# The products of zeros ahead of the first K, split between the two halves of TensorE's array

## The chip, the cores and the metric

The kernel runs on all 8 cores of one Trainium2 chip, each core with one batch element of its own and with no exchange between cores. The metric is device time in microseconds of the slowest core. Cores 0 to 3 are one die, cores 4 to 7 the other.

## The reference, cut to what matters

Attention with rotary embedding, a residual and a layer norm, then a product with an FP8-rounded weight, a residual and a layer norm. Each core has S = 2048 rows of D = 1024, with H = 16 heads of 64.

```python
xq = (x @ wq_w.T + wq_b).reshape(bs, seq_len, H, HD)
xk = (x @ wk_w.T + wk_b).reshape(bs, seq_len, H, HD)
xv = (x @ wv_w.T + wv_b).reshape(bs, seq_len, H, HD)
xq = _apply_rope(xq, cos, sin)
xk = _apply_rope(xk, cos, sin)
scores = jnp.einsum('bhqd,bhkd->bhqk', q, k) / np.sqrt(HD)
attn = jax.nn.softmax(scores.astype(jnp.float32), axis=-1)
out = jnp.einsum('bhqk,bhkd->bhqd', attn, v)
...
x = _layernorm(x + attention(x, ...), axis=-1)
x = _layernorm(x + ffn(x, weight, bias), axis=-1)   # x and weight rounded to e4m3
```

The products of zeros that this case is about are no part of what is computed: nothing reads their results.

## The kernel before

Attention goes by pairs of heads p (8 of them) and by blocks of 256 queries c (8), 64 blocks (p, c) in all. A block has 8 steps of 256 keys. A step n is: `scores(n)` on TensorE (8 matmuls of 256 columns, L576: the two heads of the pair sit in rows 0 to 63 and 64 to 127 of the array, and write two different banks of PSUM), the exponential on ScalarE (L684, into one of four buffers of `PT`), and `pv(n)` on TensorE (16 matmuls of 65 columns, L597). TensorE's order is written out in one loop over m, two steps for each m; between them lie the jobs in `FILL`: K, Q and V projections of later pairs (L518, L528), and near the end the products with the FP8 weight (L538) and the transposes ahead of them (L553). VectorE applies bias and rotation (`rope_unit`, L803 to L818), normalises blocks, and makes the layer norms.

The opening is a chain. TensorE's first real work is job `k` of columns 0 to 255 (L506, 8 matmuls of 256 columns), which waits for the weights `wk` and the first block of `xT`. It is followed by job `q` (L506 too), which waits for `wq`. Each result goes through ScalarE (L667) and the four operations of `rope_unit`, and `scores(0)` waits for both. Behind `scores(0)` come the second `k` and `q` (L506) and the first V (L528, 32 matmuls of 128 columns), then `scores(1)`.

Ahead of the first K, TensorE waits only for VectorE's memset of `PT[:, 3, 0:512]` to zero, and then runs `turn_over(36)`: 36 matmuls of 128 rows and 512 columns, zeros on zeros, into `ps_pv` (L607). Between the job `q` and `scores(0)` it runs `turn_over(6)`, six more. In `scores(0)` slot 0 of `ps_sc` is written; `ps_pv` is first written by `pv(0)`.

Of the kernel before, what the change touches and what calls it, by code (L numbers as in the profile page):

```python
# [256 lines left out]
def build_nc():  # L257
# [22 lines left out]
    def sb(name, shape, dt=F32, offset=None):  # L280
        size = int(np.prod(shape[1:])) * {F32: 4, BF16: 2, F8: 1}[dt]
        if offset is None:
            offset = top[0]
            top[0] += (size + 31) // 32 * 32
        return nc.alloc_sbuf_tensor_at(name, list(shape), dt, offset=offset)
# [20 lines left out]
    PT = sb("PT", (128, 4, 1024), BF16)  # L306
# [23 lines left out]
    with ExitStack() as ctx:  # L330
        ps_sc = ctx.enter_context(nc.psum_tensor("ps_sc", [128, 3, 1024], F32))
        ps_pv = ctx.enter_context(nc.psum_tensor("ps_pv", [128, 512], F32))
# [160 lines left out]
        def _(e):  # L493
# [49 lines left out]
            def transposes(t):  # L543
                e.wait_ge(yq_ok, t + 1)
                e.wait_ge(eye8_ok, 1)
                if t < TAIL:
                    e.wait_ge(exp_done, 2 * T_AT[t])
                else:
                    e.wait_ge(exp_done, NSTEP + t - TAIL - 2)
                for half in range(2):  # L550
                    for m in range(4):
                        ct = 4 * half + m
                        i = e.matmul(ps_sc[:, t_slot(t), ct * 128:(ct + 1) * 128],  # L553
                                     yq8[:, t % 2, ct * 128:(ct + 1) * 128], eye8[:], start=True, stop=True)
                    i.then_inc(t_mm, 1)

            def scores(n):
                b, sub = step(n)
                p, c = BLOCKS[b]
                if n >= 2:  # L560
                    e.wait_ge(exp_done, n - 1 if n < NOPEN + 2 else n - 2)
                if n == NOPEN + 2:
                    e.wait_ge(nrm, NRM_READ[2])
                for t, m in T_AT.items():
                    if n == 2 * m + 2:
                        e.wait_ge(t_dve, t + 1)
                        e.wait_ge(t_act, t + 1)
                if sub == 0:
                    e.wait_ge(rope, 4 * (q_unit(p, c) + 1))
                if K_NEW[k_unit(p, sub)] == n:  # L570
                    e.wait_ge(rope, 4 * (k_unit(p, sub) + 1))
                for k in range(2):
                    kt = 2 * sub + k
                    for half in range(2):
                        r0 = half * 64
                        i = e.matmul(ps_sc[:, slot(n), half * 512 + k * 256:half * 512 + k * 256 + 256],  # L576
                                     kT[r0:r0 + 64, p % 4, kt * 128:(kt + 1) * 128],
                                     qT[r0:r0 + 64, QPLACE[p, c // 2] % 8, (c % 2) * 256:(c % 2) * 256 + 256],
                                     start=True, stop=True, tile_position=(r0, 0))
                i.then_inc(sc_done, 1)  # L580

            def pv(n):
                b, sub = step(n)
                p, c = BLOCKS[b]
                e.wait_ge(exp_done, n + 1)
                if n == 0:
                    e.wait_ge(ones_ok, 1)
                if sub == 0 and b >= 3:
                    e.wait_ge(nrm, NRM_READ[b - 1 if b > 3 else 0])
                if V_NEW[JIDX["V", p, sub // 2]] == n:  # L590
                    evicted(e, JIDX["V", p, sub // 2])
                for k in range(2):
                    kt = 2 * sub + k
                    for half in range(2):
                        for t in range(2):
                            a = 65 * (2 * half + t)
                            i = e.matmul(acc_of(b)[:, a:a + 65],  # L597
                                         PT[:, n % 4, half * 512 + k * 256 + t * 128:half * 512 + k * 256 + (t + 1) * 128],
                                         va[:, p % 4, kt, half * 65:half * 65 + 65],
                                         start=(kt == 0 and a == 0), stop=(kt == NT - 1 and a == 195),  # L600
                                         skip_group_check=True)
                i.then_inc(pv_done, 1)

            def turn_over(count):

                for _ in range(count):
                    e.matmul(ps_pv[:, 0:512], PT[:, 3, 0:128], PT[:, 3, 0:512], start=True, stop=True)  # L607

            e.wait_ge(zeros_ok, 1)
            turn_over(36)  # L610
            for m in range(-1, NPER + 1):
                fill = FILL.get(m, ())
                if m == 0:
                    turn_over(6)
                    scores(0)
                    for j, lo, hi in fill:
                        job_part(j, lo, hi)
                    fill = ()
                    scores(1)
                elif 0 < m < NPER:  # L620
                    scores(2 * m)
                    scores(2 * m + 1)
                for t, at_m in T_AT.items():
                    if at_m == m:
                        transposes(t)
                if m >= 1 and m not in JOB_FIRST:
                    pv(2 * m - 2)
                    pv(2 * m - 1)
                for j, lo, hi in fill:
                    job_part(j, lo, hi)  # L630
                if m in JOB_FIRST:
                    pv(2 * m - 2)
                    pv(2 * m - 1)
# [105 lines left out]
        def _(e):  # L739
# [3 lines left out]
            def evac(j):  # L743
# [3 lines left out]
                e.wait_ge(job_mm, j + 1)  # L747
                if kind in "KQ":
                    _, p, c = job
                    u = UNIT[job]  # L750
                    e.wait_ge(rope, 4 * (u - 2) + 2)
                    bias_s = bk_s if kind == "K" else bq_s
                    e.tensor_scalar_add(raw[:, u % 2, :], ps, bias_s[:, p:p + 1]).then_inc(dve_out, 1)  # L753
                elif kind == "V":
                    _, p, v = job
                    if p < 2:
                        e.wait_ge(ld_bv0, 16)
                    else:
                        e.wait_ge(ld_bvr, 16)
                    if p >= 4:  # L760
                        e.wait_ge(pv_done, 8 * (FINAL_B[p - 4] + 1))
                    e.wait_ge(ones_ok, 1)
                    dst = va.ap()[:, p % 4, 4 * v:4 * v + 4, :].rearrange("p t (h d) -> p t h d", d=65)[:, :, :, 0:64]
                    bv = bv_s.ap()[:, p * 128:(p + 1) * 128].rearrange("p (o h d) -> p o h d", o=1, d=64)
                    e.tensor_add(dst, ps.rearrange("p (t h d) -> p t h d", t=4, d=64),  # L765
                                 bv.to_broadcast([128, 4, 2, 64])).then_inc(dve_out, 1)
                else:

                    _, t, c2 = job  # L770
                    cols = slice(c2 * 512, (c2 + 1) * 512)
                    if t < TAIL:
                        if t >= 4:
                            e.wait_ge(st_out[t % 4], 16 * (t // 4))
                        e.scalar_tensor_tensor(zf[:, t % 4, cols], xr[:, t, cols], rstd[:, t % 4:t % 4 + 1], ps,  # L775
                                               ALU.mult, ALU.add).then_inc(dve_out, 1)
                    else:
                        e.wait_ge(z_sum, t - TAIL + 1)
                        e.tensor_add(zf[:, t % 4, cols], zf[:, t % 4, cols], ps).then_inc(dve_out, 1)
# [245 lines left out]
```

## Time and profile before

| | |
|---|---|
| median of 3 runs | 601.3 us (601.22 to 602.3) |
| profiled execution, its own time | 601.16 us |
| its span, slowest core (core 6) | 599.6 us |
| spans of the cores | 596.2 to 599.6 us |
| TensorE matmul busy | 557.8 us (93%) |
| ScalarE busy | 519.5 us (87%) |
| VectorE busy | 380.2 us (63%) |
| mean granted clock of TensorE | 0.980 on core 6, 0.989 on core 1 |

The span runs from the first to the last instruction of a core; the time has 1.6 us more. All times inside the profile count from the span's start. A row of the timeline merges like instructions that follow each other on one engine, so its second number is the time from the start of the first to the end of the last. The granted clock that the profile lists starts at 1.00 for the first microseconds although the matmuls there run at half speed; their own spacing is what tells the speed there.

### The profile page before, as it was taken

How to read it: one execution, taken by the hardware profiler on the slowest of the kernel's cores; microseconds unless marked ns; L12 is line 12 of the kernel's file. 1: busy time of each engine (PE TensorE's matmuls, PEld its weight loads, DVE VectorE, ACT ScalarE, POOL GpSimd, SP SyncE). 2: the span in 40 equal slices, each digit the busy share in tenths (PEclk: the TensorE clock that was granted, in tenths of full speed). 3: DMA queues.
4: the chain of work that ended last, by engine and by line, in shares of the span. 5: the costliest groups of instructions: out<-in, count | busy, mean ns of one | idle time of the engine just before them, and what ended most of it. 6: DMA issues, size and time to landing. Idle time of an engine off the chain costs nothing.

```text
span 599.6 us, 22131 instructions; the slowest of 8 cores (596.2 to 599.6 us)
## 1 busy us (share of the span) xinstructions
PE 557.8 (93%) x8122; PEld 359.1 (60%) x8122; DVE 380.2 (63%) x892; ACT 519.5 (87%) x596; POOL 36.9 (6%) x64
## 2 busy tenths in 40 slices
PE   7688999999999999999999999799999998897964
PEld 3455567577567667677666775455555655554631
DVE  0333756666766666678667776746876676666466
ACT  1377899999999999999999999889999998999944
POOL 9001000001000000001000000001001000100000
PEclk9999999999999999999999999899999998999888
DMA  7999914002201300402200000023402620532253
GB/s 125 171 251 276 282 45 90 3 3 41 51 3 20 73 3 5 88 21 54 37 21 20 20 3 3 1 38 58 120 38 37 143 37 37 130 84 74 107 106 142
DMA packets 14023, 42.88 MB, mean 72 GB/s; under 512 B 1952, under 2 KB 2080, under 8 KB 12896
## 3 DMA queue, kind: packets, MB, share of 16 engines
q0 software_dynamic: 8304, 28.05, 23.3%
q1 hardware_dynamic: 5616, 13.41, 6.8%
q8 instruction: 70, 1.15, 0.8%
q14 instruction: 33, 0.27, 0.1%
HBM read 43.56 MB, written 8.39 MB: 87 GB/s over the span
## 4 chain that ended last, share of the span: by engine, by line
PE 81%; DVE 7%; issue 5%; ACT 4%; DMA 2%; DVEq 0%; ACTq 0%; POOL 0%; POOLq 0%
PE ps_sc L576 21%; PE ps_pv L597 20%; PE ps_j L518 18%; PE ps_j L528 10%; PE ps_j L538 8%; ACT PT L684 3%; DMA xT<-xTc 2%; PE ps_sc L553 1%; DVE bn L860 1%; DVE bn L861 1%; DVE yq L872 1%; PE ps_sc L597 1%; DVE on_s L831 0%; DVE t L806 0%; DVE zf L783 0%
## 5 line engine op out<-in xcount | busy, mean ns | idle before, releaser
L684 ACT ACTIVATE PT<-ps_sc 128x1024 bf16<-128x1024 f32 x512 | 497.0, 1023 | 39.8 <-PE ps_sc L576 25.4
L597 PEld LDWEIGHTS ps_pv<-va,PT 128*128 128x128 bf16 x3968 | 147.0, 98 | 56.1 <-issue 40.2
L597 PE MATMUL ps_pv<-va,PT 128*128 128x65 bf16 x3968 | 169.6, 195 | 4.8 <-DVE on_s L831 2.5
L576 PE MATMUL ps_sc<-qT,kT 64*128 64x256 bf16 x2048 | 161.4, 274 | 11.5 <-ACT PT L684 5.1
L576 PEld LDWEIGHTS ps_sc<-qT,kT 64*128 64x128 bf16 x2048 | 79.2, 94 | 71.7 <-issue 55.7
L528 PE MATMUL ps_j<-wv,xT 128*128 128x128 bf16 x1024 | 67.2, 219 | 1.8 <-ACT raw L667 1.1
L518 PE MATMUL ps_j<-xT,wq 128*128 128x512 bf16 x248 | 63.4, 379 | 1.8 <-ACT raw L667 1.4
L518 PE MATMUL ps_j<-xT,wk 128*128 128x512 bf16 x248 | 63.4, 380 | 0.2
L528 PEld LDWEIGHTS ps_j<-wv,xT 128*128 128x128 bf16 x1024 | 57.7, 98 | 8.8 <-issue 8.2
L538 PE MATMUL ps_j<-wfq,yqT 128*128 128x512 bf16 x232 | 61.1, 387 | 0.1
L803 DVE TENSOR_TENSOR t<-raw,tab_s 128x512 bf16<-128x512 bf16 (+1 forms) x66 | 27.6, 417 | 50.6 <-ACT raw L667 36.5
L775 DVE SCALAR_TENSOR_TENSOR zf<-xr,rstd,ps_j 128x512 f32<-128x512 f32 x28 | 20.9, 747 | 34.3 <-PE ps_j L538 34.2
L765 DVE TENSOR_TENSOR va<-ps_j,bv_s 128x512 bf16<-128x512 f32 x32 | 22.2, 694 | 30.6 <-PE ps_j L528 18.4
L835 DVE TENSOR_TENSOR xr<-xr,on_s 128x256 f32<-128x256 f32 x64 | 27.2, 425 | 11.4 <-DVE on_s L831 11.4
L518 PEld LDWEIGHTS ps_j<-xT,wq 128*128 128x128 bf16 x248 | 19.8, 97 | 24.2 <-issue 8.3
L518 PEld LDWEIGHTS ps_j<-xT,wk 128*128 128x128 bf16 x248 | 19.8, 97 | 22.0 <-issue 6.3
L753 DVE TENSOR_SCALAR raw<-ps_j,bq_s 128x512 bf16<-128x512 f32 x28 | 21.0, 750 | 16.0 <-PE ps_j L518 16.0
L538 PEld LDWEIGHTS ps_j<-wfq,yqT 128*128 128x128 bf16 x232 | 19.1, 99 | 19.3 <-issue 5.1
L831 DVE TENSOR_TENSOR on_s<-ps_pv,rc_s 128x256 f32<-128x256 f32 x62 | 26.4, 425 | 6.5
L753 DVE TENSOR_SCALAR raw<-ps_j,bk_s 128x512 bf16<-128x512 f32 x28 | 21.0, 750 | 14.3 <-PE ps_j L518 14.3
L806 DVE STREAM_SHUFFLE t<-t 128x256 f32<-128x256 f32 (+1 forms) x66 | 28.6, 434 | 1.0 <-issue 0.4
L479 POOL DMA_DIRECT2D zf<-bfrep x14 | 12.2, 874 | 257.0 <-DVE zf L775 257.0
(73 smaller groups left out, 330.3 us busy)
## 6 DMA issues: line engine op xcount, KB each, us to landing
xr<-x POOLq DMA_DIRECT2D x8, 1024.0 KB, 48.8
zf<-bfrep POOLq DMA_DIRECT2D x16, 512.0 KB, 5.9
out<-zf SPq DMA_DIRECT2D x15, 512.0 KB, 3.0
xT<-xTc POOLq DMA_DIRECT2D x8, 512.0 KB, 22.5
wst<-wfh SPq DMA_DIRECT2D x16, 256.0 KB, 2.7
wk<-wkg POOLq DMA_DIRECT2D x8, 256.0 KB, 4.2
wq<-wqg POOLq DMA_DIRECT2D x8, 256.0 KB, 6.2
wv<-wvg POOLq DMA_DIRECT2D x8, 256.0 KB, 4.9
```

The costliest lines, as they stand in the source:

```text
L518: i = e.matmul(ps, w[:, cc, :], xT[:, 2 * c:2 * c + 2, cc, :], start=(cc == 0), stop=(cc == NC - 1))
L528: i = e.matmul(ps[:, k * 128:(k + 1) * 128], xT[:, 2 * v + k // 2, cc, (k % 2) * 128:(k % 2 + 1) * 128], wv[:, p % 2, cc, :], start=(m == ...
L538: i = e.matmul(ps, yqT[:, t % 2, cc, :], wfq[:, cc, c2 * 512:(c2 + 1) * 512], start=(cc == 0), stop=(cc == NC - 1))
L576: i = e.matmul(ps_sc[:, slot(n), half * 512 + k * 256:half * 512 + k * 256 + 256], kT[r0:r0 + 64, p % 4, kt * 128:(kt + 1) * 128], qT[r0:r ...
L597: i = e.matmul(acc_of(b)[:, a:a + 65], PT[:, n % 4, half * 512 + k * 256 + t * 128:half * 512 + k * 256 + (t + 1) * 128], va[:, p % 4, kt, ...
L684: e.activation(PT[:, n % 4, :], ps_sc[:, slot(n), :], AF.Exp, bias=SHIFT, scale=0.125).then_inc(exp_done, 1)
L753: e.tensor_scalar_add(raw[:, u % 2, :], ps, bias_s[:, p:p + 1]).then_inc(dve_out, 1)
L765: e.tensor_add(dst, ps.rearrange("p (t h d) -> p t h d", t=4, d=64), bv.to_broadcast([128, 4, 2, 64])).then_inc(dve_out, 1)
L803: e.tensor_mul(t1[:, 0:w], raw[:, u % 2, 0:w], tab[:, c, 0, at0:at0 + w]).then_inc(rope, 1)
L806: e.stream_shuffle(t3[:, 0:w].bitcast(F32), t2[:, 0:w].bitcast(F32), mask=SWAP).then_inc(rope, 1)
L831: e.tensor_mul(on, acc[:, :, :, 0:64], rc.to_broadcast([128, 2, 2, 64])).then_inc(nrm, 1)
L835: e.tensor_add(xsl, xsl, on).then_inc(nrm, 1)
```

## The change

`turn_over` issues other products. One count is now 14 matmuls in place of one: a product of 512 columns in the lower half of the array (rows 64 to 127), eight of 64 columns in the upper half (rows 0 to 63), one of 256 columns in the lower half, and four of 64 in the upper. The lower half writes columns 512 to 1023 of slot 0 of `ps_sc`, the upper half columns 0 to 511, another bank. The first call goes from 36 to 12 counts, the second from 6 to 1. Operands are still the zeros in `PT[:, 3]`.

```diff
+            def upper(width, count):
+                for k in range(count):
+                    e.matmul(ps_sc[:, 0, width * k:width * k + width], PT[0:64, 3, 0:128], PT[0:64, 3, 0:width],
+                             start=True, stop=True, tile_position=(0, 0))
+
+            def lower(width, count):
+                for k in range(count):
+                    e.matmul(ps_sc[:, 0, 512 + width * k:512 + width * k + width], PT[64:128, 3, 0:128],
+                             PT[64:128, 3, 0:width], start=True, stop=True, tile_position=(64, 0))
+
             def turn_over(count):
                 for _ in range(count):
-                    e.matmul(ps_pv[:, 0:512], PT[:, 3, 0:128], PT[:, 3, 0:512], start=True, stop=True)
+                    lower(512, 1)
+                    upper(64, 8)
+                    lower(256, 1)
+                    upper(64, 4)
 
             e.wait_ge(zeros_ok, 1)
-            turn_over(36)
+            turn_over(12)
...
                 if m == 0:
-                    turn_over(6)
+                    turn_over(1)
```

## Rows read from the trace of the kernel before

**Rows 1.** The page, part 1: TensorE's busy time, share and instructions.

```profile
PE 557.8 (93%) x8122; PEld 359.1 (60%) x8122; DVE 380.2 (63%) x892; ACT 519.5 (87%) x596; POOL 36.9 (6%) x64
```

**Rows 2.** Chain of work that ended last, core 6: start us, us, what.

```profile
2.25 10.42 DMA xT<-xTc
```

**Rows 3.** Timeline of core 6, opening: start us, us, engine line operation [idle before].

```profile
1.91 9.59 PE L607 MATMUL ps_pv<-PT 128*128 128x512 bf16 x36 [1.91 <-DVE PT L741]
...
2.29 0.15 PEld L607 LDWEIGHTS ps_pv<-PT 128*128 128x128 bf16 x1 [0.28 <-issue]
...
2.71 0.15 PEld L607 LDWEIGHTS ps_pv<-PT 128*128 128x128 bf16 x1 [0.28 <-issue]
...
12.80 1.03 PE L506 MATMUL ps_j<-xT,wk 128*128 128x256 bf16 x8 [1.30 <-DMA xT<-xTc]
...
14.24 1.03 PE L506 MATMUL ps_sc<-xT,wq 128*128 128x256 bf16 x8 [0.41 <-DMA wq<-wqg]
...
15.11 1.46 PE L607 MATMUL ps_pv<-PT 128*128 128x512 bf16 x6
...
17.70 0.39 PE L576 MATMUL ps_sc<-qT,kT 64*128 64x256 bf16 x4 [1.13 <-DVE qT L818]
...
18.02 1.05 PE L506 MATMUL ps_sc<-xT,wk 128*128 128x256 bf16 x8
...
18.91 1.04 PE L506 MATMUL ps_j<-xT,wq 128*128 128x256 bf16 x8
...
21.03 1.95 PE L528 MATMUL ps_j<-wv,xT 128*128 128x128 bf16 x32 [1.09 <-ACT raw L667]
```

**Rows 4.** Timeline of core 6: two steps' products of 65 columns, following each other.

```profile
24.91 0.41 PE L597 MATMUL ps_pv<-va,PT 128*128 128x65 bf16 x8
25.16 0.41 PE L597 MATMUL ps_sc<-va,PT 128*128 128x65 bf16 x8
```

**Rows 5.** Timeline of core 3, TensorE in the opening.

```profile
1.91 9.37 PE L607 MATMUL ps_pv<-PT 128*128 128x512 bf16 x36 [1.91 <-DVE PT L741]
13.29 1.03 PE L506 MATMUL ps_j<-xT,wk 128*128 128x256 bf16 x8 [2.01 <-DMA xT<-xTc]
14.83 1.65 PE L506 MATMUL ps_sc<-xT,wq 128*128 128x256 bf16 x8 [0.51 <-DMA wq<-wqg]
16.27 2.57 PE L607 MATMUL ps_pv<-PT 128*128 128x512 bf16 x6
18.87 0.39 PE L576 MATMUL ps_sc<-qT,kT 64*128 64x256 bf16 x4
```

**Rows 6.** Busy times by stretch, core 3: the number after POOL's is the granted clock.

```profile
15.00:16.00 1.00, 1.00 (x7) 0.74 (x6) 0.75 (x4) 0.00 (x0) 0.29 (x1) 0.55 1.03 131
```

**Rows 7.** Timeline of core 7, TensorE in the opening.

```profile
1.91 10.50 PE L607 MATMUL ps_pv<-PT 128*128 128x512 bf16 x36 [1.91 <-DVE PT L741]
13.28 1.03 PE L506 MATMUL ps_j<-xT,wk 128*128 128x256 bf16 x8 [0.88 <-DMA xT<-xTc]
```

**Rows 8.** Timeline of core 6 in a stretch at half clock.

```profile
377.11 0.87 PE L597 MATMUL ps_pv<-va,PT 128*128 128x65 bf16 x16 [1.33 <-DVE on_s L831]
377.91 1.03 PE L576 MATMUL ps_sc<-qT,kT 64*128 64x256 bf16 x8
```

**Rows 9.** Timelines of cores 0, 0, 3 and 6: first scores, and a Q job.

```profile
17.14 0.39 PE L576 MATMUL ps_sc<-qT,kT 64*128 64x256 bf16 x4 [1.10 <-DVE qT L818]
...
99.14 1.02 PE L518 MATMUL ps_j<-xT,wq 128*128 128x512 bf16 x4
...
100.12 1.02 PE L518 MATMUL ps_j<-xT,wq 128*128 128x512 bf16 x4
...
99.32 1.02 PE L518 MATMUL ps_j<-xT,wq 128*128 128x512 bf16 x4
```

**Rows 10.** Busy times by stretch, core 6, late (the granted clock as before).

```profile
370.00:380.00 10.00, 8.49 (x128) 5.40 (x124) 7.46 (x20) 9.06 (x11) 0.00 (x0) 0.87 0.01 2
550.00:560.00 10.00, 8.38 (x113) 5.38 (x110) 5.95 (x12) 9.22 (x16) 0.00 (x0) 0.83 0.13 54
```

## The prediction

> **What bounds the kernel.** I read the page first, then the cores, then the chain that ended last, then the timeline of the opening on every core, and last the stretches in which the granted clock fell. TensorE is busy 93% of the span [rows 1]: later work of this kernel has little room in which to catch up. But the zeros stand ahead of all that. The chain shows that up to 12.8 us the kernel waits for a transfer: the first block of xT is on its way from 2.25 us for 10.42 us [rows 2], and the first K product starts at 12.80 [rows 3]. The zeros end at 1.91 + 9.59 = 11.50, so 1.30 us of idle time lies between; on core 3 it is 2.01 [rows 5], on core 7 0.88 [rows 7]. Nothing reads the zeros, so how long they take is worth nothing by itself, as long as they end before the transfer does. What they do is to keep TensorE at work, and that sets its clock. Here the reader is to look at spacing: at the start the weight loads come 0.42 to 0.43 us apart [rows 3], half of full speed (1.2 GHz of 2.4). A product of 256 columns at full speed costs 0.11 us (8 from 18.02 to 18.91 [rows 3]), so one of 512 costs 0.216. The last one in a row shows some 0.16 us more (the 8 from 18.91 take 1.04).
>
> When the clock rose follows from the lengths. On core 6, 36 x 0.216 + 0.16 = 7.94 us would be full speed throughout; the row has 9.59; the difference of 1.65, over 0.211 for each slow one, is 7.8 slow products, 3.3 us. The same sum gives 2.9 us on core 3 (9.37) and 5.2 us on core 7 (10.50) [rows 3, 5, 7].
>
> **The first call.** It removes 36 x 512 = 18,432 columns and adds 12 x 768 in each half of the array, the same number in all. If the halves run side by side the stream is half as long. That they can is in the scores: four products of 256 columns in alternate halves take 0.39 us [rows 3], which is two in a row (2 x 0.11 + 0.17), while four in a row would be 0.61. All of those have one length; a long one beside eight short ones no row shows. The bounds: side by side, a group is the longer of lower (0.324) and upper. The nearest row to a short one is the product of 65 columns with its own weight load, 8 in 0.25 us, 0.031 each [rows 4], so 12 take 0.375. One after the other, a group is 0.324 + 0.375 = 0.70. At half clock the short one is (377.91 - 377.11) / 16 = 0.050 [rows 8], 0.60 a group, and the lower half takes 768 / 512 x 0.427 = 0.64: 0.65. I take side by side, as the scores are the row nearest in kind: same halves, same two banks.
>
> The Trainium skill, in TensorEngine Tiling (Array Packing), Key Properties, says that tiles of the array operate independently, which would give this sum. Against it stands the Trainium skill's TensorE: Matmul & The Clock Gate, Part 3, The mechanism: matmuls both start and end strictly in program order. Taken at its word a short product would have to outlast the long one issued before it, which leads to the second rival below.
>
> On core 6 the slow part (3.3 us) then holds 5.1 groups, and the other 6.9 take 2.6 us: the zeros end near 8.0 in place of 11.5. On core 7: 8 groups slow, 4 in 1.5, end near 8.8. If the clock never rose in them, 12 x 0.65 = 7.8, end near 9.9. So TensorE now idles 3 to 5.5 us ahead of the first K, where it idled 0.9 to 2.0.
>
> **What that does to the clock.** Core 3 shows how little is needed: after 2.01 us idle, a K job and 0.51 us idle, the granted clock in the stretch from 15 to 16 us is 0.55 [rows 5, 6], the lower of its two levels, and its q job takes 1.65 us where the K job took 1.03. Cores 6 and 7, with 1.30 and 0.88 us ahead of K, kept theirs [rows 3, 7]. With 3 to 5.5 us I expect it to fall on every core by the K or q job. A K job of 8 products costs 8 x (0.214 - 0.111) = 0.82 more at half clock. On core 6 the K job then ends its stream at 14.5, 0.27 later than the q job started (that one waited 0.41 for wq, which hides the rest); with the q job's own 0.82 this is 1.1. If the clock is back 2.9 us after dense work starts, as core 3 showed at the very start, part of q is fast and it is 0.75. I take 0.9.
>
> **The second call** goes from 6 products (1.46 us [rows 3]) to one group, 0.4 to 0.65 us. Scores(0) waits for the rotation anyway, 1.13 us after the zeros are through, so this gains nothing. But the cover is gone: the idle time ahead of scores(0) goes from 1.13 to about 2 us, the size that was part of core 3's fall, right after a weak stretch. Next in line are scores(0), k and q again, and V. A fall there costs 2 x 0.82 = 1.6 us, and 0.2 for the scores (8 of 256 columns at half clock take 1.03 [rows 8]); were V slow too, 32 x 0.053 = 1.7 more. On which cores it falls depends on chance, but the time is that of the slowest of eight, four of which lie within 1 us, so I count it: 1.6.
>
> **What is given back.** Core 0 starts its scores at 17.14 and core 3 at 18.87, 1.73 apart; at the Q job near 99 us they are 0.98 apart, and core 6, 1.17 ahead of core 3 at the scores, is 0.80 ahead [rows 3, 5, 9]. So a late start is partly absorbed for a core that was early, 0.4 at core 6, and not for a late one. I subtract 0.4 of 2.5.
>
> Sum: 0.9 + 1.6 - 0.4 = +2.1 us, on an execution of 601.16 (599.6 of span and 1.6 around it), which the median of 601.3 agrees with: 603.3.
>
> **Rivals.**
> - One fall alone: the clock is back by scores(0) and stays. +0.9 to 1.1 less up to 0.4: 602.1. For it: K, q and the zeros are 3.5 us in one piece by then. Chance 17%.
> - The halves run one after the other, short products held until the long one ends. 12 groups have the old number of columns and 144 x 0.004 = 0.6 us more; the zeros end near 12.1 on core 6 and 13.0 on core 7, still ahead of K at 12.80 and 13.28. Nothing moves but the idle time ahead of scores(0): 601.4. This is the time that the rule of ends in program order, from the Trainium skill's page named above, would give. For it: no row shows unequal lengths. Chance 13%.
> - Side by side, but the clock holds all the same, as if the idle time did not count: 601.3. Against it: core 3. Chance 9%.
> - The slow clock lasts through V and beyond, because zeros in half-height products do not raise it: 0.9 + 0.2 + 1.6 + 1.7 and the next K: +4 to 5, about 605.5. Chance 12%.
> - Faster: the work is now shifted against the moments at which the late falls of the clock happen. On core 6 two stretches late in the span stand at 0.87 and 0.83 [rows 10], 1.3 and 1.7 us of full clock each. If one such fall is missed on each of the four late cores, and the opening costs under 0.5, it gains 1.2: 600.0. Two things must meet, and it decides only if the shift at the opening is under about 1 us. Chance 8%.
> - The forecast has the remaining 41%.
>
> **Range and chances.** What 0.2% (1.2 us) and less does, a measurement of this kernel can't tell from nothing. The forecast by itself runs from 602.4 (fall in k or q alone) to 604.6 (V partly slow). With the rivals at about no change, and part of the long one, the range is 600.9 to 605.4; below it lies the faster case and above it half of the long slow one. Slower by over 0.2%: the forecast nearly whole, the long slow clock, and a little of the single fall: 55%. Within: 36%. Faster: 9%.
>
> **What would show it.** The timeline of the opening: 12 groups that end near 8 to 9 us (side by side) or past 12 (in turn); idle time ahead of the first L506 of 3 to 5.5 us; the first L506 rows at up to 1.9 us in place of 1.03; the gap ahead of the first L576 near 2 us; the second pair of L506 rows and the V row (1.95 before) longer or not; the start of the first scores, 17.70 before, 0.8 to 1.1 later; at 99 us, 2 us later. The forecast is wrong if the short products wait for the long ones, if the clock outlives the idle time, or if late falls of the clock change by more than the opening does.

## The result and the profile of the changed kernel

The changed kernel takes 604.05 us (median of 5 runs, 602.41 to 604.96) where the kernel before took 601.22 on the same chip (5 runs, 600.45 to 602.3). The ratio is 1.0045, with a 95% interval from 1.0027 to 1.0062: slower by 1.6 to 3.7 us. The forecast was 603.3. Some executions of the experiments below fell into a slower state of the chip (631 to 667 us); every ratio and mean here leaves them out.

The page, part 1: TensorE has 140 more products, 42 fewer in the old form and 182 in the new one, and is 2.1 us less busy [rows 1], each on the slowest core of its profile.

```profile
PE 555.7 (92%) x8262; PEld 361.7 (60%) x8262; DVE 380.0 (63%) x892; ACT 519.0 (86%) x596; POOL 36.8 (6%) x64
```

The view of the cores: span, and mean granted clock. Two cores, 0 and 7, stand 2 to 5 us above the others and have the lowest clock.

```profile
core 0: 602.5 us, clock 0.972
...
core 3: 598.3 us, clock 0.980
core 4: 597.4 us, clock 0.985
...
core 7: 602.4 us, clock 0.971
```

The timeline of TensorE's opening on core 0, one of the two slowest (start us, us, engine, line and operation, idle time before). It answers to [rows 3].

```profile
2.50 0.63 PE L613 MATMUL ps_sc<-PT 64*128 64x512 bf16 x1
...
3.14 0.63 PE L613 MATMUL ps_sc<-PT 64*128 64x512 bf16 x1
...
5.06 0.38 PE L613 MATMUL ps_sc<-PT 64*128 64x512 bf16 x1
5.09 0.36 PE L607 MATMUL ps_sc<-PT 64*128 64x64 bf16 x7
...
5.39 0.38 PE L613 MATMUL ps_sc<-PT 64*128 64x512 bf16 x1
...
13.59 1.86 PE L506 MATMUL ps_j<-xT,wk 128*128 128x256 bf16 x8 [5.89 <-DMA xT<-xTc]
15.25 1.91 PE L506 MATMUL ps_sc<-xT,wq 128*128 128x256 bf16 x8
...
19.55 0.61 PE L576 MATMUL ps_sc<-qT,kT 64*128 64x256 bf16 x4 [1.64 <-DVE qT L834]
20.09 1.89 PE L506 MATMUL ps_sc<-xT,wk 128*128 128x256 bf16 x8
21.77 1.91 PE L506 MATMUL ps_j<-xT,wq 128*128 128x256 bf16 x8
...
24.77 3.57 PE L528 MATMUL ps_j<-wv,xT 128*128 128x128 bf16 x32 [1.09 <-ACT raw L683]
```

Four things are to be seen. A group of 14 products starts 0.33 us after the one before it at full clock (5.06 to 5.39) and 0.64 after it at half clock (2.50 to 3.14): the two halves run side by side. TensorE then idles 5.89 us ahead of the first K, which waits for xT as before. K and q take 1.86 and 1.91 where they took 1.03 [rows 3]. And on this core the clock stays low through the second k and q and the whole of V, 3.57 us in place of 1.95.

The same view of core 4, one of three cores (2, 4 and 5) that have their clock back at the first scores and lose it in the second k, and of core 3, one of three (1, 3 and 6) that have it back by the first scores and keep it:

```profile
12.97 1.86 PE L506 MATMUL ps_j<-xT,wk 128*128 128x256 bf16 x8 [4.96 <-DMA xT<-xTc]
...
18.74 0.39 PE L576 MATMUL ps_sc<-qT,kT 64*128 64x256 bf16 x4 [1.94 <-DVE qT L834]
19.06 1.58 PE L506 MATMUL ps_sc<-xT,wk 128*128 128x256 bf16 x8
20.44 1.92 PE L506 MATMUL ps_j<-xT,wq 128*128 128x256 bf16 x8
...
23.44 1.95 PE L528 MATMUL ps_j<-wv,xT 128*128 128x128 bf16 x32 [1.09 <-ACT raw L683]
```

```profile
13.15 1.86 PE L506 MATMUL ps_j<-xT,wk 128*128 128x256 bf16 x8 [4.48 <-DMA xT<-xTc]
...
19.11 0.39 PE L576 MATMUL ps_sc<-qT,kT 64*128 64x256 bf16 x4 [1.64 <-DVE qT L834]
19.44 1.05 PE L506 MATMUL ps_sc<-xT,wk 128*128 128x256 bf16 x8
...
22.45 1.95 PE L528 MATMUL ps_j<-wv,xT 128*128 128x128 bf16 x32 [1.09 <-ACT raw L683]
```

The busy times by stretch of core 0: the number after POOL's is the granted clock. It falls while TensorE does nothing, ahead of K, and is low again, or still, at V; by 30 us it is on its way up.

```profile
10.00:12.00 2.00, 0.00 (x0) 0.00 (x0) 0.00 (x0) 0.00 (x0) 2.00 (x6) 0.97 1.06 160
12.00:13.00 1.00, 0.00 (x0) 0.00 (x0) 0.00 (x0) 0.00 (x0) 1.00 (x4) 0.50 0.91 136
...
26.00:28.00 2.00, 2.00 (x21) 2.00 (x20) 0.00 (x0) 0.00 (x0) 0.00 (x0) 0.50 0.96 133
28.00:30.00 2.00, 1.20 (x12) 0.52 (x9) 0.69 (x1) 1.01 (x2) 0.00 (x0) 0.76 1.07 176
```

A Q job that starts at 99.14 on core 0 of the kernel before [rows 9] starts at 104.30 there now. Over the eight cores it moves from 99.48 to 101.71 on average, and from 100.12 to 104.50 on the latest core.

One more row had no counterpart. The transfers of core 0 between 9 and 13 us hold one packet of 0.02 MB (16 KB) of a queue of instructions (queue: packets, MB, share of 16 engines). On the eight cores it starts at 9.7 to 10.9 us; the kernel before has its first such packet at 25.3 to 27.4 us.

```profile
q8 instruction: 1, 0.02, 1.4%
```

### The profile page after: what moved, and what is told of

Read it like the earlier page. It is cut to its first block, busy times and chain, and to the rows that moved or that the text cites. A ratio compares the mean times of both kernels' runs of the same rounds, so it can differ in the third digit from the quotient of the medians.

```text
span 602.5 us, 22411 instructions; the slowest of 8 cores (597.4 to 602.5 us)
## 1 busy us (share of the span) xinstructions
PE 555.7 (92%) x8262; PEld 361.7 (60%) x8262; DVE 380.0 (63%) x892; ACT 519.0 (86%) x596; POOL 36.8 (6%) x64
## 4 chain that ended last, share of the span: by engine, by line
PE 80%; DVE 7%; issue 6%; ACT 4%; DMA 2%; DVEq 0%; ACTq 0%; POOL 0%; POOLq 0%
PE ps_sc L576 21%; PE ps_pv L597 20%; PE ps_j L518 18%; PE ps_j L528 11%; PE ps_j L538 8%; ACT PT L700 3%; DMA xT<-xTc 2%; PE ps_sc L553 1%; DVE bn L876 1%; DVE bn L877 1%; DVE yq L888 1%; PE ps_sc L506 1%; PE ps_sc L597 1%; ACT raw L683 0%; DVE on_s L847 0%
## 5 line engine op out<-in xcount | busy, mean ns | idle before, releaser
L528 PE MATMUL ps_j<-wv,xT 128*128 128x128 bf16 x1024 | 68.8, 222 | 1.7 <-ACT raw L683 1.1
L528 PEld LDWEIGHTS ps_j<-wv,xT 128*128 128x128 bf16 x1024 | 59.3, 99 | 9.0 <-issue 8.2
```

The source lines that it names most:

```text
L528: i = e.matmul(ps[:, k * 128:(k + 1) * 128], xT[:, 2 * v + k // 2, cc, (k % 2) * 128:(k % 2 + 1) * 128], wv[:, p % 2, cc, :], start=(m == ...
```

## The experiments

The theories: **A**, the idle time ahead of the first K lets the clock fall, and this is the loss. **B**, the products in halves of the array are at fault. **C**, the short second call is. **D**, either call alone does no harm. **I** came up with the first results: more TensorE instructions bring the packet of instructions forward, and with it delay the transfer of xT or stall TensorE.

What the runs gave, read in each profile from the same rows. The times inside the profile are us from the span's start, as means over eight cores, and for the Q job mean and latest core; the ratio is to the kernel before on the same chip, with its 95% interval. The expectations were written on a base of 601.2 us, from which a ratio of 1.001 is 0.6 us.

| kernel | zeros end | xT lands | first K | first scores | Q job | ratio |
|---|---|---|---|---|---|---|
| before | 11.83 | 12.79 | 12.92 | 18.05 | 99.48, 100.12 | |
| changed | 8.05 | 13.18 | 13.31 | 19.24 | 101.71, 104.50 | 1.0045 [1.0027, 1.0062] |
| e1, 24 counts | 18.81 | 13.76 | 18.75 | 24.43 | 108.00, 110.39 | 1.0148 [1.0123, 1.0173] |
| e2, whole array, 18 and 2 | 8.25 | 12.96 | 13.09 | 19.09 | 101.94, 102.75 | 1.0035 [1.0022, 1.0047] |
| e3, one half alone | 17.42 | 13.26 | 17.36 | 23.23 | 105.90, 107.57 | 1.0091 [1.0072, 1.0109] |
| e4, 12 and 4 counts | 8.30 | 13.84 | 13.98 | 19.80 | 101.77, 102.60 | 1.0045 [1.0028, 1.0062] |
| e5, whole array, 18 and 6 | 8.07 | 12.43 | 12.56 | 18.51 | 100.89, 101.95 | 1.0037 [1.0024, 1.0049] |
| e6, whole array, 36 and 2 | 11.83 | 12.57 | 12.76 | 17.77 | 99.83, 101.61 | 1.0008 [0.9998, 1.0019] |
| e7, long pairs, 36 and 6 | 12.15 | 12.41 | 12.70 | 17.73 | 100.29, 101.55 | 1.0019 [1.0009, 1.0030] |
| e8, whole array, 40 and 10 | 13.06 | 12.61 | 13.15 | 18.11 | 99.63, 100.83 | 1.0008 [0.9997, 1.0019] |
| e9, changed, then whole | 12.09 | 13.68 | 13.82 | 19.05 | 100.26, 101.63 | 1.0028 [1.0014, 1.0042] |
| e10, 196 of 110 columns | 12.46 | 13.20 | 13.36 | 18.67 | 100.28, 101.76 | 1.0019 [1.0009, 1.0030] |
| e11, changed again | 8.17 | 13.20 | 13.33 | 19.20 | 101.94, 103.19 | 1.0041 [1.0026, 1.0056] |

**e1: the changed kernel with twice the first call.**

```diff
-            turn_over(12)
+            turn_over(24)
```

> The halves as in the changed kernel, but 24 groups ahead of the first K in place of 12; the second call stays at 1 group. Theory A (the zeros end 4.5 to 6 us before the first K, TensorE idles, its clock falls, and K, q and on some cores all of the opening run at half clock): 24 groups at 0.64 us slow and 0.33 us fast end near 11.3 to 12.4 us, as the 36 whole products did; the clock stays up and the time is 601.2 to 601.8. Theory B (products of half the height do not keep the clock, whatever their number): the first K still takes 1.86 us, 603.5 to 604.5. Theory C (the short second call does the harm): the first K takes 1.03 us but the second L506 pair is slow on some cores, 602.5 to 603.5.

It is slower by 1.48%, and none of the three theories has its time in this run. The zeros end at 18.81 on average in place of near 12, because TensorE stops in them for 3.1 to 5.8 us, on all eight cores. Core 5, timeline:

```profile
9.18 0.38 PE L613 MATMUL ps_sc<-PT 64*128 64x512 bf16 x1
...
14.75 0.21 PE L607 MATMUL ps_sc<-PT 64*128 64x64 bf16 x1 [5.12 <-issue]
...
20.28 1.05 PE L506 MATMUL ps_j<-xT,wk 128*128 128x256 bf16 x8
```

"issue" names no wait of the program. What the trace has beside it is the one packet of instructions, which lands at 13.3 us, 1.5 ahead of the restart. On each of the eight cores the stall begins behind the same product, the 217th recorded one, and 226 weight loads, and ends 1.3 to 1.5 us after the packet has landed; so TensorE had run out of instructions, as far as a trace can tell. The DMA queues are full at that time (share 0.99 from 9 to 13 us). The Trainium skill's Runtime: NRT & Kernel Launch, Instruction fetch mechanics, says that instructions are fetched in blocks of 16 KiB over a DMA queue of the engine's own, and that the cost of passing from one block to the next is mostly hidden. The size agrees with the packet of 0.02 MB; that it is hidden doesn't hold here, and the 5.12 us decide. In the changed kernel the packet comes at about the same time, but its 168 products ahead of K have ended by then, and nothing stops. K itself is at full clock (1.05), though TensorE had stopped for 5.12 us: the 5.5 us of zeros behind the stop had brought the clock back.

**e2: whole-array products, half as many.** No product in a half of the array, the same length of zeros as the changed kernel.

```diff
-            turn_over(36)
+            turn_over(18)
...
-                    turn_over(6)
+                    turn_over(2)
```

> The kernel before, whole-array products, but 18 ahead of the first K in place of 36, and 2 in place of 6 in the second call. Theory A: the zeros end near 7.5 to 8.5 us as in the changed kernel, the clock falls, 603.5 to 604.5, with first K rows of 1.86 us. Theory B (the halves are at fault): whole products keep the clock, 601.2 to 601.8.

1.0035, against 1.0045 of the changed kernel, with intervals that overlap. Core 0:

```profile
13.28 1.87 PE L506 MATMUL ps_j<-xT,wk 128*128 128x256 bf16 x8 [5.32 <-DMA xT<-xTc]
...
21.02 1.91 PE L506 MATMUL ps_j<-xT,wq 128*128 128x256 bf16 x8
```

The idle time, the slow K (on seven of eight cores) and the slow second q are all there without any split. That refutes B as the main cause and bears A out, a little below its range (603.3 on the base of 601.2, where 603.5 to 604.5 was expected).

**e3: all of the changed products in one half.** The lower products go to rows 0 to 63 too, and their results to columns from 0.

```diff
-                    e.matmul(ps_sc[:, 0, 512 + width * k:512 + width * k + width], PT[64:128, 3, 0:128],
-                             PT[64:128, 3, 0:width], start=True, stop=True, tile_position=(64, 0))
+                    e.matmul(ps_sc[:, 0, width * k:width * k + width], PT[0:64, 3, 0:128],
+                             PT[0:64, 3, 0:width], start=True, stop=True, tile_position=(0, 0))
```

> The changed kernel with all products, long and short, in the upper half and in one bank, 12 groups and 1 group. Nothing can run side by side now, so the zeros should take twice as long: 12 groups of 1.28 us slow and 0.66 us fast, ending near 11.5 to 12.9 us. Theory A: the first K takes 1.03 us again, 601.2 to 602.2. Theory B (half the height is not enough for the clock): the products stay at half clock to the end, 15.4 us, hold the first K back to 17.5 us, and the time is 605 or more.

In one half the products run one after the other, and the zeros end at 17.4 us, on all cores alike. Core 0:

```profile
1.91 0.58 PE L613 MATMUL ps_sc<-PT 64*128 64x512 bf16 x1 [1.91 <-DVE PT L757]
2.29 0.63 PE L607 MATMUL ps_sc<-PT 64*128 64x64 bf16 x8
...
17.36 1.89 PE L506 MATMUL ps_j<-xT,wk 128*128 128x256 bf16 x8
```

The 64-column products now begin 0.38 us after the 512-column one (1.91 to 2.29), where in the changed kernel both begin together. So side by side in the changed kernel needs the two halves. Theory B's forecast for this run came true, and A's didn't: 15.4 us of such products without a gap never raised the clock on any of the eight cores, and K is at half clock behind them (1.89). Both halves side by side did raise it: on core 0 of the changed kernel by 5.06. So the loss of e3 is another than that of the changed kernel: here the zeros hold K back, to 17.36 us.

**e4: the changed kernel with a longer second call.**

```diff
-                    turn_over(1)
+                    turn_over(4)
```

> The changed kernel with 4 groups in place of 1 in the second call, so that the zeros after the q job last 1.3 us at full clock or 2.6 at half as before. Theory A with both calls at work: the first fall stays (first K 1.86 us), the second stretch of half clock and the long one shrink: 602.0 to 603.0. If the second call does nothing: 603.5 to 604.5. If the second call is all of the loss: 601.2.

No core has a slow stretch behind the first scores. Core 0:

```profile
13.59 1.87 PE L506 MATMUL ps_j<-xT,wk 128*128 128x256 bf16 x8 [5.49 <-DMA xT<-xTc]
...
19.62 0.38 PE L576 MATMUL ps_sc<-qT,kT 64*128 64x256 bf16 x4
19.93 1.05 PE L506 MATMUL ps_sc<-xT,wk 128*128 128x256 bf16 x8
```

Yet the ratio is 1.0045, that of the changed kernel, and A's 602.0 to 603.0 was missed. The run isn't a clean undoing, though. Its xT landed 0.66 us later on average (13.84 against 13.18), and its 42 further products come with new stops behind a packet of instructions: 0.45 to 1.19 us on seven of eight cores between the first scores and the Q job, 0.6 on average, where the profile of the changed kernel has none. Each may hide a gain of that order. Two ratios with 0.17% to either side can also differ by 0.24% (0.17 x 1.41), 1.4 us, by chance. So C accounts for the slow stretches behind the scores; what they are worth in the total this run can't tell.

**e5 to e8 ran on one chip and share the runs of the kernel before (601.08 us). e5: the first call alone shortened, whole array.**

```diff
-            turn_over(36)
+            turn_over(18)
```

> The kernel before with only its first call shortened, from 36 whole products to 18; the second stays at 6. Theory A (idle time ahead of K lets the clock fall; the first call's length is what counts): K and q at half clock, the first scores near 19 us, the Q job near 99 us at 100.5 to 101.5 on all cores, none past 103, because the six products after q bring the clock back; 602.2 to 603.2. Theory D (either call alone is harmless, only both together cost): 601.2.

1.0037 [1.0024, 1.0049]: the first call alone costs the greater part, and D is refuted. q is at half clock for all or most of its length on every core, and K on four (0, 1, 5, 7; partly, 1.18 us, on 3 and 4); the rest of the opening isn't. On cores 2 and 6 K is still at full clock behind 3.6 and 3.8 us of idle time, and on core 0 it isn't behind 3.12: the length of the gap alone doesn't say which job falls. A short stop like that of e1 appears later. Core 0, then core 2:

```profile
11.97 1.86 PE L506 MATMUL ps_j<-xT,wk 128*128 128x256 bf16 x8 [3.12 <-DMA xT<-xTc]
...
54.24 0.54 PE L597 MATMUL ps_sc<-va,PT 128*128 128x65 bf16 x11 [1.43 <-issue]
```

```profile
12.04 1.03 PE L506 MATMUL ps_j<-xT,wk 128*128 128x256 bf16 x8 [3.62 <-DMA xT<-xTc]
13.71 1.85 PE L506 MATMUL ps_sc<-xT,wq 128*128 128x256 bf16 x8 [0.63 <-DMA wq<-wqg]
```

A packet of instructions had landed at 52.8 us, 1.4 ahead of the stop's end. Such stops stand on six of the eight cores, 0.65 us on average between the first scores and the Q job, where the kernel before has 0.05. They matter to the reading: the first scores start only 0.46 us later than before, the Q job 1.41. Theory A missed here too, by a little: 603.4 for 602.2 to 603.2, and Q jobs at 99.8 to 102.0 for 100.5 to 101.5.

**e6: the second call alone shortened, whole array.**

```diff
-                    turn_over(6)
+                    turn_over(2)
```

> The kernel before with only its second call shortened, from 6 whole products to 2. Theory A: first K and q at full clock (1.03 us), the idle time ahead of the first scores is near 2 us in place of 1.1, and on a few of the eight cores the second k and q run slow (+1.7 us there); 601.3 to 602.6. If the second call is as costly as the whole change: 603.5 or more. If it does nothing: 601.2.

1.0008 [0.9998, 1.0019]: no difference that can be told from none. And yet three of the cores (1, 3, 4) lose their clock behind the scores, and core 6 from its q job on. Core 3:

```profile
12.90 1.03 PE L506 MATMUL ps_j<-xT,wk 128*128 128x256 bf16 x8 [1.32 <-DMA xT<-xTc]
...
17.96 0.40 PE L576 MATMUL ps_sc<-qT,kT 64*128 64x256 bf16 x4 [1.96 <-DVE qT L818]
...
19.21 1.91 PE L506 MATMUL ps_j<-xT,wq 128*128 128x256 bf16 x8
...
22.24 3.57 PE L528 MATMUL ps_j<-wv,xT 128*128 128x128 bf16 x32 [1.12 <-ACT raw L667]
```

Here it is, the second fall of the forecast, alone, with V at 3.57 again. Those four reach the Q job at 99.9 to 101.6 us, the others at 97.9 to 99.2. At the end it is worth at most 1.1 us (upper end of the interval).

**e7: halves side by side, but long.** The changed kernel with one product of 512 columns in each half, so 84 products of zeros where the changed kernel has 182, and the old length. The counts in the expectation's first sentence are garbled; these 84 against 182 are meant.

```diff
                     lower(512, 1)
-                    upper(64, 8)
-                    lower(256, 1)
-                    upper(64, 4)
+                    upper(512, 1)
...
-            turn_over(12)
+            turn_over(36)
...
-                    turn_over(1)
+                    turn_over(6)
```

> Both halves of the array at work, but in pairs of equal products (512 columns in the lower half, 512 in the upper), 36 pairs and 6 pairs, so the same duration as 36 and 6 whole products from 168 less 96 instructions more than the changed kernel has fewer of them: 84 matmuls in place of 182. Theory A with instruction supply as the cause of the first experiment's 5 us stall: no stall, zeros end at 11.3 to 12.5 us, K at 1.03 us, 601.0 to 601.8. Theory B (split products do harm whatever their number): 603 or more.

1.0019 [1.0009, 1.0030]: split zeros of the old length keep the clock for K but cost 0.5 to 1.8 us all the same, above A's range and below B's. Core 3:

```profile
13.32 1.03 PE L506 MATMUL ps_j<-xT,wk 128*128 128x256 bf16 x8 [1.08 <-DMA xT<-xTc]
...
77.34 0.28 PE L576 MATMUL ps_sc<-qT,kT 64*128 64x256 bf16 x1 [1.11 <-issue]
```

All eight cores have such a stop at 76 to 78 us, of 0.28 to 1.11; its packet lands at 75.9 on this core. On core 0 of the kernel before it lands at 76.2 and the stop is 0.41; its other cores have none. The opening itself lost nothing: the first scores start at 17.73, 0.3 ahead of the kernel before, and the Q job 0.8 behind it. The stops, 0.73 us on average, are most of that. One core (5) also lost its clock near 26 us.

**e8: whole array, longer zeros.** To ask whether still more cover gains.

```diff
-            turn_over(36)
+            turn_over(40)
...
-                    turn_over(6)
+                    turn_over(10)
```

> The kernel before with more zeros, 40 and 10 in place of 36 and 6, so that TensorE idles less ahead of K and ahead of the first scores. Theory A: no core loses its clock in the opening, but on before's cores only one had lost it (0.6 us), and cores whose clock rises late now run zeros until 13.3 us and hold K back by up to 0.5: between 600.8 and 601.8. A gain beyond 0.2% would show that the idle time of 1 to 2 us costs more than I think.

1.0008 [0.9997, 1.0019]: no gain, and no loss either. Core 2:

```profile
13.47 1.04 PE L506 MATMUL ps_j<-xT,wk 128*128 128x256 bf16 x8
...
18.33 0.40 PE L576 MATMUL ps_sc<-qT,kT 64*128 64x256 bf16 x4 [0.79 <-DVE qT L818]
```

On five of eight cores K no longer waits for xT, but for the zeros, and on average the first scores start at 18.11 against 18.05.

**e9 to e11 ran on one chip (kernel before: 601.32 us). e9: the changed products, and whole-array ones behind them that fill the idle time.** `whole(n)` is n times the old product.

```diff
             turn_over(12)
+            whole(17)
...
                     turn_over(1)
+                    whole(4)
```

> The changed kernel as it is, its 12 groups and 1 group in halves, with whole-array products of 512 columns behind them: 17 ahead of K and 4 ahead of the first scores. The split products are untouched; only the idle time is filled, to near 11.5 to 12.5 us and to 1.2 us behind q. Theory A (idle time lets the clock fall): K and q at 1.03 us on every core, no slow stretch before 30 us, and nearly all of the loss is gone: 601.2 to 602.2. Theory B (the split products themselves cost): 603.5 to 604.5, as the changed kernel. Theory I (part of the loss is that 182 short instructions need an instruction packet fetched near 10 us, in front of the first xT): xT lands 0.5 to 1 us later than before even here, so 601.7 to 602.5.

1.0028 [1.0014, 1.0042], with the changed kernel at 1.0041 [1.0026, 1.0056] on the same chip. Core 1:

```profile
13.47 1.03 PE L506 MATMUL ps_j<-xT,wk 128*128 128x256 bf16 x8 [1.19 <-DMA xT<-xTc]
14.80 1.03 PE L506 MATMUL ps_sc<-xT,wq 128*128 128x256 bf16 x8 [0.30 <-DMA wq<-wqg]
```

With the idle time filled, K and q are back at 1.03, except for q on cores 0 and 2, where xT landed at 14.5 to 14.6 us and the idle time was 2.8 to 2.9. The Q job is at 100.26 on average in place of 101.94. In the time of the slowest core the point estimates give a third of the loss back, with intervals that overlap. None of the three theories had it: 602.9 on the base of 601.2 lies above A and I and below B. xT landed 0.9 us later than before (13.68), as I expected. What the idle time was worth shows better in the mean over the cores, below.

**e10: as many instructions as the changed kernel's and more, at the old length.** 196 whole-array products of 110 columns: 21,560 columns, where the kernel before has 42 x 512 = 21,504.

```diff
-                    e.matmul(ps_pv[:, 0:512], PT[:, 3, 0:128], PT[:, 3, 0:512], start=True, stop=True)
+                    e.matmul(ps_pv[:, 0:110], PT[:, 3, 0:128], PT[:, 3, 0:110], start=True, stop=True)
...
-            turn_over(36)
+            turn_over(168)
...
-                    turn_over(6)
+                    turn_over(28)
```

> The kernel before, whole-array products and the same 18,432 and 3,072 columns, but cut into 168 and 28 products of 110 columns: the duration of before with about as many instructions as the changed kernel. Theory I (the early instruction packet delays the first xT): a packet of 16 KB near 10 us, xT landing at 13.1 to 13.8 us on average in place of 12.4 to 12.9, K at full clock, 601.7 to 602.5. Without such an effect: 601.2 and xT landing as before.

1.0019 [1.0009, 1.0030]. So whole-array products of the old length, cut shorter, cost 0.5 to 1.8 us, as theory I expected. Core 2, where K is at full clock and starts at 15.04:

```profile
15.04 1.03 PE L506 MATMUL ps_j<-xT,wk 128*128 128x256 bf16 x8 [2.19 <-DMA xT<-xTc]
```

On this core the packet of instructions is on its way from 12.1 to 13.3 us, ahead of xT. It isn't so on every core: on 0, 4 and 7 it starts only after xT has landed.

**e11: the changed kernel, unaltered, for a second profile and as the bar for e9 and e10.**

> The changed kernel once more, unaltered, beside the two others on the same chip: 603 to 604.5, and again cores with long slow stretches (first V at 3.57 us) as the slowest. If its time is near 602, the differences between chips or runs are larger than the terms that I tell apart.

1.0041 [1.0026, 1.0056]: the result stands. Which cores are slow behind the scores changes from run to run: 0, 2, 4, 5 and 7 in the first profile, all but core 5 in this one.

**What the runs show together.** In the time of the slowest core, whole-array products that leave the same idle time cost 1.0035 and 1.0037 (e2, e5); the old length costs 1.0008 (e6, e8), or 1.0019 with more instructions (e7, e10), with intervals that overlap. The mean span of all eight cores over all executions is steadier. Its difference to the kernel before on the same chip, in us with a 95% interval, and the mean granted clock of each:

| kernel | mean span | clock, before |
|---|---|---|
| changed (e11) | +2.3 [2.0, 2.7] | 0.977, 0.985 |
| e9, changed, then whole | +0.9 [0.6, 1.3] | 0.985, 0.985 |
| e10, 196 of 110 columns | +1.0 [0.6, 1.3] | 0.985, 0.985 |
| e7, long pairs | +0.9 [0.5, 1.3] | 0.985, 0.985 |
| e5, 18 and 6 | +1.8 [1.5, 2.1] | 0.982, 0.985 |
| e2, 18 and 2 | +2.0 [1.5, 2.4] | 0.979, 0.985 |
| e4, 12 and 4 counts | +2.0 [1.4, 2.7] | 0.980, 0.985 |
| e6, 36 and 2 | +0.3 [0.0, 0.7] | 0.984, 0.985 |
| e8, 40 and 10 | +0.3 [-0.1, 0.7] | 0.986, 0.985 |

e9 leaves the split products as they are and fills the idle time: the clock is all back, and with it 1.4 us (0.3 to either side) of the changed kernel's 2.3. What remains, 0.9, is what e10 costs with no split and the clock untouched. So in the mean the idle time and its clock are the greater part, and what goes with the number of instructions is the rest, as far as two equal sizes can show it (e9 has 203 products of zeros, e10 196, the changed kernel 182). e5 and e2 read higher than 1.4 because they have stops behind packets of instructions besides, 0.65 and 0.68 us on average before the Q job. The second call is the small part: 0.3 by itself (e6). e4, 2.0 for 2.3, would agree, but has its stops and its later xT in the way.

Two things are not settled. The first is how the instructions cost their 0.9 us. It doesn't go in proportion to their number, as e7 costs as much with 84 products. There it is mostly the stops, with xT no later than before; in e10 the opening is later, with xT at 13.20. That an early packet of instructions delays xT is a correlation: the six kernels without a packet before 18 us have it land at 12.41 to 12.96 us on average, the seven profiles with one at 13.18 to 13.84. In e3 and e10 the packet starts ahead of xT's landing on ten of the sixteen cores, with xT at 13.58 on average, and behind it on the other six, with 12.65. That fits, but a late xT is also more likely to have a packet ahead of it, and no run moved the packet alone. The second is what the long slow stretches of cores 0 and 7 add to the slowest core, beyond the mean: e6, which has two of them, leaves room for 1.1 us, e4 for 1.4.

## Why the prediction was right, and where not

It forecast the time (603.3 for 604.05), the sign, and the chain: side by side, idle time, a fall of the clock, a later opening. e5 and e9 bear that chain out. By its steps:

- **The first call.** Side by side was right; the rival that the halves run in turn is refuted by 0.33 us for a group, where it needed 0.70. The Trainium skill's rule that was weighed there (TensorE: Matmul & The Clock Gate, Part 3, The mechanism: starts and ends in program order) doesn't have the consequence that was drawn from it, as that 0.33 shows; whether the ends are in order this profile can't show, since ends are modelled. The size of the fast group was over-priced: taken 0.375 by the product of 65 columns [rows 4], measured 0.33. That is its lower half's 768 columns, the other bound (0.324), so the short products hid fully. The slow group was 0.65 by the sum and 0.64 measured. The zeros end at 7.5 to 8.9 us; forecast 8.0 to 8.8.
- **The idle time.** Forecast 3 to 5.5 us, measured 4.5 to 6.1. The zeros ended a little earlier, and xT landed 0.4 later on average than in the kernel before (13.18 against 12.79). The forecast held xT's landing fixed, and gave the 140 further products and their weight loads no price. A packet of instructions now comes at 10 us, and 0.9 us of the loss goes with the number of instructions (e9, e10): that step is what it missed.
- **The first fall** (taken 0.9). K takes 1.86 on all eight cores, and the first scores start at 19.24 in place of 18.05: 1.2 on average, of which 0.4 is xT. So the fall itself cost 0.8. Right.
- **The second fall** (taken 1.6). In the opening it is there: from the first scores to V core 3 needs 3.34 us, core 4 4.70 and core 0 5.22, so 0, 1.4 and 1.9 against 3.33 before [rows 3]. On core 0 V takes 1.6 more on top. As a term of the total it was mis-sized: by itself it cost at most 1.1 us in the slowest core and 0.3 in the mean (e6, four cores slow), and taken away it gave back nothing measurable (e4, where the later xT and new stops stand against it).
- **Given back** (taken 0.4). Right in size where there was no second fall: cores 1, 3 and 6 go from the first scores to the Q job in 81.0 us on average, 0.4 less than those three took before. The other five need 82.4 to 84.8, so that over all eight the delay grows from 1.2 us at the scores to 2.2 at the Q job.
- **The rivals.** "One fall alone" is what cores 1, 3 and 6 show; they don't set the time. "The slow clock lasts through V" happened on two cores, 0 and 7, the slowest by 2 us in that execution, so the path that set this time was the rival's and not the forecast's. It had 12% and a wrong reason: side by side, the half-height products do raise the clock (core 0 by 5.06). It is zeros in one half alone that don't (e3). V falls slow just as well behind whole-array zeros (e6, core 3). "The clock holds" is refuted. "Faster" showed in no run: the best two, e6 and e8, stand at 1.0008.

The good agreement of the sum is so partly luck. In the mean over the cores the second fall was over-priced (1.6 for 0.3), and what filled its place, the 0.9 that goes with the instructions, was in none of the terms. On the two slowest cores of the profile it was under-priced (1.6 for 1.9 and V's 1.6).

## What to carry to other kernels

Work that is there only to hold a clock must last until nearly the moment at which the real work starts: its length in time counts, not its columns, and two halves side by side last half as long. Idle gaps of 0.1 to 1.5 us ahead of K were harmless in the kernel before, one of 2.0 there cost q its clock, and those of 4.5 to 6.1 in the changed one cost every core the clock of K. Cover with few, long instructions: here 196 short ones of the same length as 42 cost 0.19% (0.09 to 0.30), and where the engine's instructions come in by DMA, the moment at which their packets meet a busy opening belongs in the forecast. Where one term is taken on the slowest core and another as a mean, undo each by itself before believing the sum, and look whether the run that undoes it has brought something new.

## What was not expected of the hardware

- TensorE stopped 5.12 us, with no wait of the program, after some 220 products and as many weight loads in 7.7 us, and went on 1.5 us after a 16 KB packet of instructions had landed (e1, core 5; 3.05 to 5.83 us on the eight cores, behind the same product on each). Shorter stops of the same kind, 0.28 to 1.43 us, stand near 54 us (e5) and 77 us (e7), each ending 1.3 to 1.6 us behind a packet. Shortening or cutting up work at the start moves them about.
- Products of zeros in one half of the array alone, 15.4 us of them without a gap, left the clock at half speed on eight of eight cores (e3; theory B had it as a possibility). In both halves at once they raised it.
- A 512-column product in one half and eight of 64 columns in the other take no longer than the long one: 0.33 us for 768 columns in each half at full clock, 0.64 at half.
